# A hybrid block on one core: the first (linear) attention is reordered, its projection folded, its row scales moved

### Which function is being tuned?

```
def phi(z): return elu(z) + 1
q, k, v = split(layernorm(x) @ Wqkv.T)             # 16 heads of 8
kv    = sum_n phi(k)[n,h,d] * v[n,h,m]             # over all 2048 rows
k_sum = sum_n phi(k)[n,h,d]
out   = (phi(q) @ kv) / (phi(q) @ k_sum + 1e-6)    # per head
x = x + out @ Wproj.T + bproj                      # first attention
h = square(relu(layernorm(x) @ W_fc.T)); y = h @ W_proj.T
x = x + (spikes of y in 5 steps) / 5               # MLP
x = x + softmax(mask(rope(q) @ rope(k).T / sqrt(128))) @ v   # q, k, v from layernorm(x)
x = x + MLP(layernorm(x))
```

### What was edited?

Keys of all four groups are multiplied first, and queries partly behind them. The row scale of the first layer norm is taken out of the products. For groups 0 and 1 the raw rows are turned and the scale goes into the Exp and Relu (`UNSCALED = 2`), tile by tile. For groups 2 and 3 the rows are scaled before they are turned (`rx`), and all scaled rows stand in `vone` for the key sum. The mean goes into a centred weight `wa` (`centre-0`), and q and k come from one plain product each, without the split. V is not formed: the key sum is taken with the scaled rows, and the value weight is multiplied into the 128x128 sum afterwards (`kxt`, `kvm`). Its head blocks and the projection become one matrix (`diag`, `fold`). The normaliser is computed apart: for the first two units of two tiles by small matmuls (`den`), for the rest by a product on POOL and a sum on DVE (`z`, `rec`). The queries are divided (`qn`) before they are turned (`qT`), and one product `pr` gives the projected output. `ao`, `heads`, `at` are gone. All spike counts are made on DVE (`ON_DVE`: 5 of 5 for the first five jobs too), so `sign` and `count` are gone. The ones-matmuls go from 16 to 9, the first transfer of rows is cut in two, small tables are issued from SP, and the order lists of all engines are new, to the end of the kernel.

```diff
-WARM_UP = 16
-ON_DVE = [3, 3, 3, 3, 3, 5, 5, 5, 5, 5, 5]
+WARM_UP = 9
+ON_DVE = [5] * 11
+UNITS = MLP_JOBS[0]
+U = len(UNITS)
+EARLY = 2
+UNSCALED = 2
 "pe":
-turn-0-0 kv-0-0 turn-0-1 kv-0-1 q-0 kv-1-0 kv-1-1 turn-0-2 q-1 acc-0 turn-0-3 kv-2-0 kv-2-1 q-2 kv-3-0 kv-3-1 acc-1
-q-3 acc-2 acc-3 centre-1 ao-0 centre-2 ao-1 at-0 pr-0 at-1 turn-1-0 ao-2 f1-0-0 turn-1-1 f1-0-1 pr-1 f1-0-2 f1-0-3
+turn-0-0 centre-0 turn-0-1 kp-0 kp-1 turn-0-2 qp-0 kp-2 turn-0-3 qp-1 acc-0 kp-3 acc-1 qp-2 acc-2 eT acc-3 qp-3 ksb
+den-0 kxt den-1 kvm centre-1 centre-2 qT-0 fold pr-0 qT-1 qT-2 turn-1-0 pr-1 pr-2 f1-0-0 f1-0-1 qT-3 f1-0-2 f1-0-3
 "act":
-w_hi-0 hi-0-0 kv_exp-0-0 hi-0-1 kv_exp-0-1 q_exp-0 kv_exp-1-0 hi-0-2 kv_exp-1-1 q_exp-1 hi-0-3 kv_exp-2-0 kv_exp-2-1
+xa-0 wa-0 xa-1 ek-0 rk-0 rk-1 ek-1 eq-0 rq-0 ek-2 eq-1 ek-3 rq-1 rk-3 eq-2 rq-2 eT rq-3 eq-3 kxt w_hi-1 qT-0 fold
 "dve":
+stats-0-0 stats-0-1 stats-0-2 stats-0-3 rx-2 phik-0 wa-1 xa-2 rx-3 phik-1 xa-3 rk-2 phiq-0 phik-2 phik-3 phiq-1 phiq-2
+kx kd ks ksb rec-0 phiq-3 rec-1 diag rec-2 w_lo-1 qn-1 w_lo-2 x1-0 rec-3 lo-1-0 qn-3 stats-1-0 x1-1 sq-0-0 x1-2 sq-0-2
 "pool":
+centre rstd-0-0 rstd-0-1 rstd-0-2 rstd-0-3 rx-0 rx-1 bias-0 bias-1 bias-2 z-2 qn-0 z-3 qn-2 bias-3 z-4 sq-0-1 rstd-1-0
...
+        def exponentials(eng, kind, g):
...
+            for t in range(TG):
+                last = eng.activation(dst[:, C * t:C * t + C], product_bank(g)[:, C * t:C * t + C], ACT.Exp,
+                                      scale=rstd[:, 0, TG * g + t:TG * g + t + 1])
...
+        def weigh_queries(eng, u):
...
+            eng.tensor_tensor(ebuf[:, u % 2, 0:C * nt].rearrange("p (t c) -> p t c", c=C), q_rows(u),
+                              ksum[:].unsqueeze(1).to_broadcast([P, nt, C]), ALU.mult).then_inc(*one(done["z", u]))
+        def divide_queries(eng, u):
...
+            eng.tensor_tensor(
+                rbuf[:, u % 2, 0:C * nt].rearrange("p (t h d) -> p t h d", t=nt, d=HD),
+                q_rows(u).rearrange("p t (h d) -> p t h d", d=HD),
+                rec[:, u % 2, 0:HEADS * nt].rearrange("p (t h) -> p t h", t=nt).unsqueeze(3).to_broadcast(
+                    [P, nt, HEADS, HD]), ALU.mult).then_inc(*one(done["qn", u]))
...
+                elif step[0] in ("kp", "qp"):
...
+                    for t in range(TG):
+                        last = nc.tensor.matmul(bank[:, C * t:C * t + C], xa[:, g, C * t:C * t + C], wa[:, o:o + C],
+                                                start=True, stop=True)
...
+                elif step[0] == "den":
...
+                        last = nc.tensor.matmul(bank[:, HEADS * t:HEADS * t + HEADS], qe[:, P * t:P * t + P], ks[:],
+                                                start=True, stop=True)
...
+                elif step[0] == "kvm":
...
+                    nc.tensor.matmul(H0[:, 3 * C:4 * C], wa[:, 2 * C:3 * C], kxt[:], start=True,
+                                     stop=True).then_inc(kvm_ready, 1)
+                elif step[0] == "fold":
...
+                    nc.tensor.matmul(H0[:, 0:C], bdT[:], wp[:], start=True, stop=True).then_inc(fold_ready, 1)
...
                 elif step[0] == "pr":
...
+                        last = nc.tensor.matmul(bank[:, C * t:C * t + C], qphi[:, o:o + C], fold[:], start=True, stop=True)
```

More of the change, by code:

```diff
@@ L126 @@
[L126 to L130, removed]
@@ L157 @@
 """,
     "dve": """
[L159 to L163, removed]
@@ L364, in raw_used, with scale_rows @@
         def raw_used(eng):
-            eng.wait_ge(w_lo[0], 1)
+            eng.wait_ge(centred[0], 1)
             eng.wait_ge(w_lo[2], 1)
+        def scale_rows(eng, g):
+            eng.wait_ge(rstd_ready[0], g + 1)
+            if g == 0:
+                eng.wait_ge(x_half, 16)
+            eng.wait_ge(x_in[g], 16)
+            ts = slice(TG * g, TG * g + TG)
+            eng.tensor_tensor(vone[:, ts, 0:C], xs[:, ts, :], rstd[:, 0, ts].unsqueeze(2).to_broadcast([P, TG, C]),
+                              ALU.mult).then_inc(*one(done["rx", g]))
@@ new lines, in copy_rows, with copy_early, copy_weights, copy_sumsT @@
+        def copy_rows(eng, copy, g):
+            eng.wait_ge(x0T_ready, g + 1)
+            copy(xa[:, g, :], (MB, H1)[g % 2][:]).then_inc(*one(done["xa", g]))
+        def copy_early(eng, copy):
+            eng.wait_ge(eT_ready, 1)
+            copy(qe, O[:]).then_inc(*one(done["eT",]))
+        def copy_weights(eng, copy, k):
+            eng.wait_ge(centred[0], 1)
+            a, b = ((0, 2 * C), (2 * C, 3 * C))[k]
+            copy(wa[:, a:b], O[:, a:b]).then_inc(*one(done["wa", k]))
+        def copy_sumsT(eng, copy):
+            eng.wait_ge(kxt_ready, 1)
+            copy(kxt[:], H1[:, 0:C]).then_inc(*one(done["kxt",]))
@@ new lines, in copy_qT, with copy_ksum, copy_fold @@
+        def copy_qT(eng, copy, u):
+            eng.wait_ge(qnT_ready, u + 1)
+            t0, nt = UNITS[u]
+            copy(qphi[:, P * t0:P * (t0 + nt)], (O, MB)[u % 2][:, 0:P * nt]).then_inc(*one(done["qT", u]))
+        def copy_ksum(eng, copy):
+            eng.wait_ge(ksb_ready, 1)
+            copy(ksum[:], P0[:, 0:C]).then_inc(*one(done["ksb",]))
+        def copy_fold(eng, copy):
+            eng.wait_ge(fold_ready, 1)
+            copy(fold[:], H0[:, 0:C]).then_inc(*one(done["fold",]))
@@ new lines, in q_rows @@
+        def q_rows(u):
+            return phi[:, UNITS[u][0]:UNITS[u][0] + UNITS[u][1], 0, :]
+        def weigh_queries(eng, u):
+            eng.wait_ge(*done["ksb",])
+            eng.wait_ge(phik_ready, G)
+            eng.wait_ge(phiq_ready, UNITS[u][0] // TG + 1)
+            if u >= EARLY + 2:
+                eng.wait_ge(z_ready, u - EARLY - 1)
+            nt = UNITS[u][1]
+            eng.tensor_tensor(ebuf[:, u % 2, 0:C * nt].rearrange("p (t c) -> p t c", c=C), q_rows(u),
+                              ksum[:].unsqueeze(1).to_broadcast([P, nt, C]), ALU.mult).then_inc(*one(done["z", u]))
@@ new lines, in product_bank, with positive @@
+        def product_bank(g):
+            return (S0, S1, P0, P1)[g]
+        def positive(eng, kind, g):
+            eng.wait_ge(kp_ready if kind == "rk" else qp_ready, g + 1)
+            if g < UNSCALED:
+                eng.wait_ge(rstd_ready[0], g + 1)
+            if g >= 2:
+                eng.wait_ge(phik_ready if kind == "rk" else phiq_ready, g - 1)
+            return (rbuf[:, g % 2, :] if kind == "rk" else hid[:, 1, 2 + g % 2, :]), done[kind, g]
+        def exponentials(eng, kind, g):
+            eng.wait_ge(kp_ready if kind == "ek" else qp_ready, g + 1)
+            if g >= 2:
+                eng.wait_ge(phik_ready if kind == "ek" else phiq_ready, g - 1)
+            dst = ebuf[:, g % 2, :] if kind == "ek" else hid[:, 1, g % 2, :]
+            signal = ek_ready if kind == "ek" else eq_ready
+            if g >= UNSCALED:
+                eng.activation(dst, product_bank(g)[:], ACT.Exp).then_inc(signal, 1)
+                return
+            eng.wait_ge(rstd_ready[0], g + 1)
+            for t in range(TG):
+                last = eng.activation(dst[:, C * t:C * t + C], product_bank(g)[:, C * t:C * t + C], ACT.Exp,
+                                      scale=rstd[:, 0, TG * g + t:TG * g + t + 1])
+            last.then_inc(signal, 1)
@@ L487, in _ @@
                     g = step[1]
-                    pool.wait_ge(*done["norm", 0, g])
+                    pool.wait_ge(mom_ready[0], g + 1)
+                    pool.wait_ge(*done["rx", g])
+                    if g < UNSCALED:
+                        pool.wait_ge(x0T_ready, g + 1)
                     if g == 0:
@@ L941, in _ @@
                         centred[k], 1)
-                    reader[bank.name] = (w_lo[k], 1)
+                    reader[bank.name] = (w_lo[k], 1) if k else done["wa", 1]
+                elif step[0] == "turn" and step[1] == 0:
+                    g = step[2]
+                    bank = (MB, H1)[g % 2]
+                    if g < UNSCALED:
+                        if g == 0:
+                            pe.wait_ge(x_half, 16)
+                        pe.wait_ge(x_in[g], 16)
+                    else:
+                        pe.wait_ge(*done["rx", g])
+                    claim(bank)
+                    for t in range(TG * g, TG * g + TG):
+                        last = nc.tensor.transpose(bank[:, C * (t % TG):C * (t % TG) + C],
+                                                   xs[:, t, :] if g < UNSCALED else vone[:, t, 0:C], id_sb[:])
+                    last.then_inc(x0T_ready, 1)
+                    reader[bank.name] = done["xa", g]
                 elif step[0] == "turn":
@@ new lines, in _ @@
+                    bank = product_bank(g)
+                    o = C if step[0] == "kp" else 0
+                    pe.wait_ge(*done["xa", g])
+                    pe.wait_ge(*done["wa", 0])
+                    claim(bank)
+                    for t in range(TG):
+                        last = nc.tensor.matmul(bank[:, C * t:C * t + C], xa[:, g, C * t:C * t + C], wa[:, o:o + C],
```

(5 more changed lines are left out.)

514 lines of the change are left out of this document (284 added, 230 removed).

### Where does the old version spend its time?

One profiled execution on the slowest core, in us unless ns is written; L12 is line 12 of the kernel. 1 busy time (PEld: TensorE's weight loads), 2 busy tenths in 40 slices (PEclk: granted clock), 3 DMA queues, 4 the chain that ended last, 5 costly groups with the idle time before them and its releaser, 6 DMA issues.

```text
span 191.4 us, 3938 instructions
## 1 busy us (share of the span) xinstructions
PE 176.8 (92%) x1265; PEld 158.5 (83%) x1268; DVE 148.2 (77%) x465; ACT 115.2 (60%) x270; POOL 48.5 (25%) x74
## 2 busy tenths in 40 slices
PE   7569997999999989889999999999999999999971
PEld 2259986998979968878988999999989989999960
DVE  1888569878578987998997787595959399945984
ACT  2239962757858898767798583175657046755340
POOL 8861000757528040023207000640000200031020
PEclk9979999999999999999999999999999999999997
DMA  5990000000000110300000000000000001100100
GB/s 171 274 298 13 3 2 0 0 3 0 0 3 2 59 53 6 110 0 0 4 2 0 3 0 0 3 0 0 7 0 0 0 3 55 55 3 0 56 28 27
DMA packets 9825, 5.96 MB, mean 31 GB/s; under 512 B 447, under 2 KB 9422, under 8 KB 9806
## 3 DMA queue, kind: packets, MB, share of 16 engines
q1 hardware_dynamic: 9086, 5.25, 9.2%
q10 hardware_dynamic: 720, 0.47, 1.0%
HBM read 4.66 MB, written 1.05 MB: 30 GB/s over the span
## 4 chain that ended last, share of the span: by engine, by line
PE 52%; DVE 9%; issue 4%; ACT 2%; DVEq 0%; ACTq 0%
PE bank_o L1127 15%; PE bank_m L1054 8%; PE bank_p L1115 7%; PE bank_s L922 5%; PE bank_s L924 5%; PE bank_s L923 4%; PE bank_h L922 2%; PE bank_h L924 2%; PE bank_h L923 2%; DVE rot L825 1%; PE bank_m L954 1%; PE bank_p L1090 1%; DVE stat L695 1%; PE bank_h L1035 1%; DVE ql L848 1%
## 5 line engine op out<-in xcount | busy, mean ns | idle before, releaser
L1127 PE MATMUL bank_o<-vone,pt 128*128 128x128 f32 x272 | 34.9, 274 | 0.0
L1127 PEld LDWEIGHTS bank_o<-vone,pt 128*128 128x128 f32 x272 | 33.4, 191 | 0.9
L1054 PE MATMUL bank_m<-wd,hid 128*128 128x128 f32 x256 | 32.3, 276 | 1.0 <-DVE hid L841 0.9
L1054 PEld LDWEIGHTS bank_m<-wd,hid 128*128 128x128 f32 x256 | 30.6, 192 | 2.0 <-DVE hid L841 1.3
L616 ACT ACTIVATE relu<-bank_h 128x512 f32<-128x512 f32 (+2 forms) x44 | 20.7, 484 | 10.4 <-PE bank_h L924 6.8
L684 ACT COPY pt<-bank_p 128x512 f32<-128x512 f32 (+3 forms) x29 | 15.0, 521 | 13.5 <-PE bank_p L1115 12.3
L476 POOL TENSOR_SCALAR veps<-mom 128x4 f32<-128x4 f32 (+2 forms) x19 | 5.2, 275 | 64.0 <-DVE mom L699 63.8
L804 DVE SCALAR_TENSOR_TENSOR spiked<-y,spiked 128x512 bf16<-128x512 f32 (+2 forms) x34 | 18.0, 529 | 0.6
L516 POOL TENSOR_TENSOR hid<-relu 128x512 f32<-128x512 f32 (+2 forms) x11 | 9.1, 843 | 36.3 <-ACT relu L616 36.3
L922 PE MATMUL bank_s<-kh,qh 128*128 128x512 f32 (+3 forms) x43 | 17.6, 410 | 0.3 <-DVE kl L848 0.2
L695 DVE BATCH_NORM_STATS2 stat<-xs 128x6 f32<-128x128 f32 x64 | 14.1, 280 | 3.5 <-DMA xs<-in_x 3.3
(11 more groups left out here) (146 smaller groups left out, 423.6 us busy)
## 6 DMA issues: line engine op xcount, KB each, us to landing
xs<-in_x SPq DMA_DIRECT2D x4, 256.0 KB, 5.2
cos_sb<-in_cos SPq DMA_DIRECT2D x4, 256.0 KB, 4.7
sin_sb<-in_sin SPq DMA_DIRECT2D x4, 256.0 KB, 5.4
out_x<-xs SPq DMA_DIRECT2D x3, 256.0 KB, 2.3
mask_sb<-in_mask SPq DMA_DIRECT2D x1, 320.0 KB, 8.0
w_fc_sb<-in_w_fc SPq DMA_DIRECT2D x1, 256.0 KB, 7.7
wd<-in_w_down SPq DMA_DIRECT2D x1, 256.0 KB, 7.8
hid<-in_w_qkv ACTq DMA_DIRECT2D x1, 192.0 KB, 3.6
```

Source lines behind the costliest of these rows:

```text
L1054: last = nc.tensor.matmul(MB[:, C * t:C * t + C], hid[:, j % 2, m, P * t:P * t + P], wd[:, m, :], start=(m == 0), stop=(m == M - 1))
L1127: last = nc.tensor.matmul(O[:, C * (i % TG):C * (i % TG) + C], pt[:, n % 3, P * b:P * b + P], v[:, k, :], start=(k == 0), stop=(k == i))
```

### How fast was the old version?

| | |
|---|---|
| time, median of 3 runs | 193.72 us (193.69 to 195.14) |
| profiled execution: span, first to last instruction (its own time is not given apart from it) | 191.4 us |
| mean granted TensorE clock | 0.985 |
| PE busy | 176.8 us (92%) |
| PEld busy | 158.5 us (83%) |
| DVE busy | 148.2 us (77%) |
| ACT busy | 115.2 us (60%) |
| POOL busy | 48.5 us (25%) |

### What was expected?

PE was taken to set the time, busy 176.8 of 191.4 us. An earlier first MLP matmul (6), less PE work (3.5) and DVE's added steps (-2) gave 7.5 us gained: 186.2 us, range 181.5 to 190.5.

### Faster or slower?

The kernel now needs 1.4% more time.

| | before | after |
|---|---|---|
| time, median (the comparison's own runs of before) | 193.70 us, 4 runs | 196.63 us, 4 runs (196.57 to 196.72) |
| ratio, 95% interval | | 1.0139 [1.0091, 1.0187] |
| profiled execution: time / span | not given / 191.4 us | 196.72 / 194.9 us |
| mean granted TensorE clock | 0.985 | 0.983 |
| busy PE / DVE / ACT / POOL | 176.8 / 148.2 / 115.2 / 48.5 us | 174.4 / 162.0 / 106.0 / 65.4 us |

A ratio is taken from the fast runs of both kernels in one comparison, a median from all its runs; the kernel before took 191.6 to 195.7 us over all comparisons.

What follows compares the result with a forecast made beforehand.

Steps and rivals of the forecast that it cites:

- Products 2 us earlier, key sum done at about 23: Start of the kernel: raw rows turned before any statistics start products 2 us earlier; key sum done at about 23, not 26.4.
- From the key sum to the first MLP matmul in 5.5 us, so 6 us earlier at 28.5: Folded chain behind the key sum: as many steps, each 128 columns wide; first MLP matmul at about 28.5 instead of 34.8.
- PE's idle time lies nearly all before 34 us: Whole kernel: PE busy 176.8 of 191.4 us, nearly all its idle time before 34 us, ahead of the first MLP matmul.
- An early start is carried through, one for one: Behind the first MLP matmul: the 6 us gained there counted in full in the sum 6 + 3.5 - 2.
- 3 to 4 us of PE work gone behind that point: Behind the first MLP matmul, where PE is full: ao products (one group) and count products (some 3 us) go.
- Spike steps on DVE at -2 us, softened by the heads that DVE no longer does: DVE, 9.27 of 10 us busy: ten more spike steps, 5 to 6 us; about 7 us less before without heads; 2 us off.
- My sentence on the slower outcome: DVE sets the pace from 45 to 80 us, ACT's tile-wise calls eat the early start: about 196.5 us; slower had 0.07.

### Why was the forecast wrong?

The forecast was 186.2 us, 7.5 us gained; measured were 196.63 us, 2.9 lost. The main cause of the loss is that the ten further spike steps on DVE lie on the path: put by themselves into an order that was otherwise left alone they cost 2.0 to 4.0 us. The gain that was to pay for them, 6 us at the first matmul of the MLP, was 0.3 us in the profiled executions; that is the largest error of the forecast. Term by term:

- **Products 2 us earlier, key sum done at about 23: held.** The first product came 3.4 us earlier (6.81 instead of 10.20), the key sum ended at 22.6.
- **From the key sum to the first MLP matmul in 5.5 us, so 6 us earlier at 28.5: this step failed, and it is the largest.** It took 12 us and the matmul stood at 34.45 (33.34 in an execution in which the clock did not fall). I had read the folded chain by its matmuls (128 columns each, 0.3 to 0.7 us) and not by its hops: key sum to DVE, turn, ACT copy, product, DVE cut, fold, ACT copy, projection, residual, turn, split, with three normalisers on DVE and POOL between them. In the fastest version, with the old order behind this stretch, it still takes 9.6 us (22.4 to 31.99). The rest was the order in the kernel as changed: the turn of query unit 1 needed its division on DVE and the bank that the centred weights held until DVE had taken them, and on DVE both stood behind another unit's normaliser. PE idled 2.06 us, and its clock fell behind it. Another bank and the division moved ahead on DVE gave 1.8 us back to the end of the kernel.
- **PE's idle time lies nearly all before 34 us: it didn't.** Of 14.6 us, 6.5 lay there, 2.6 between there and the last 10 us, and 5.5 in the last 10, so a gain of 6 us at the head asked for nearly all of the idle time there, or for work of PE's own to go. In the fastest version PE still idles 6.4 us there; the 2.8 us that it gains come from 2.7 us less work.
- **An early start is carried through, one for one: held once the way was clear.** With the old order behind the new attention, one fill on POOL moved back and the second unit's start moved ahead, the first matmul 2.8 us earlier gave 2.7 us at the 21st and 2.6 at the last; the time was 191.47 us, 0.9885 [0.9834, 0.9936], the fastest measured. Without those two moves 2.7 us at the first matmul were gone by 62 us.
- **3 to 4 us of PE work gone behind that point: failed in size.** Behind the first MLP matmul PE is busy 147.9 us instead of 148.5, 0.6 us less. I had added up the busy times of the groups that go, 3 us of it for the counts; taking the counts out alone lowered PE's busy time there by 0.9 us in the kernel before and by 1.7 in the fastest version. Why it is so much less than the groups' own figures is not shown. Of PE's 2.4 us less in all, 1.8 lie ahead of that point.
- **Spike steps on DVE at -2 us, softened by the heads that DVE no longer does: too small.** Signs and counts replaced by DVE steps alone cost 4.0 us in the kernel before, and beside the new attention 2.0 to 3.4 us by the times and 2.6 behind the first MLP matmul in the trace. The lower price beside the new attention may be the heads' doing; that was not tested. I read 9.27 of 10 us busy and still took the extra steps at less than half of their length. The forecast also took them at their old length: in the changed kernel all 44 spike steps together take 29.3 us, and 23.8 in the fastest version with the same 44 steps put in.
- **My sentence on the slower outcome** (DVE sets the pace from 45 to 80 us, and ACT's calls of one tile each eat the early start) gave about 196.5 us, at 7 in 100; its sum, 193.7 + 6 - 3, is 196.7. That this is close to the measured 196.63 us is partly luck. Its first half is what happened from 60 us on: DVE 19.23 of 20 us busy between 60 and 80, PE 17.76. Its second half is not: ACT's busy time fell from 115.2 to 106.0 us, and there was no early start to eat.

As a chain of versions, each against the kernel before in its own comparison, by ratios and by medians: the new attention with the old order behind it 0.9885 (-2.2 us; -2.4 by the medians); with the spike steps all on DVE 1.0058 (+3.4; +2.0); with the new order of everything behind 1.0059 (0.0; +1.6); with the bank claim, the late division and the clock behind them, the kernel as changed, 1.0139 (+1.5; +1.8). The signs of three steps agree in both; whether the new order behind costs anything isn't settled.

What stays open is POOL's part. With 13 unused POOL products of 128x512 the kernel before took 11.3 us longer, with 13 fills that read nothing 0.3: POOL's reads stretch DVE's steps. In the changed kernel DVE's steps beside POOL are some 11 us longer in sum than in the kernel before (2.5 to 13.7), but no run took POOL's reads away alone. Moving eleven squares from POOL to ACT took 4.1 us off the spike steps, and the time rose by 1.3 us; leaving the normaliser products out won 2.9 us, with DVE's sums gone too. How much of the two main terms is this stretching isn't settled.

### What carries over to other kernels?

Price a dependent chain by its hops from engine to engine and by what else stands in those engines' lists, not by the width of its matmuls; the same stretch before the change, 8.4 us from the key sum's end to the first MLP matmul, would have been a nearer estimate of the new chain (9.6 us at best) than 5.5. Don't expect an engine that is 93% busy in its stretch to absorb more: ten spike steps, 5.8 us by their lengths when little runs beside them, cost 2.0 to 4.0 us net of the work on PE and ACT that they replaced. When a rewrite loses, put its parts on the old order one at a time and follow one kind of step through the trace: a constant lead shows at a glance where time was won and where one fill or one bank claim gives it away. And look at a second execution before you take such a lead to a tenth of a us: the same lists reached the first MLP matmul at 34.76 and 35.94 us.

### What did the hardware show that I had not expected?

- POOL instructions that read SBUF stretch DVE instructions with two SBUF operands (128x512: 0.65 to 1.63 us; 128x1024: 1.22 to 1.84 and 2.29), and fills on POOL do not; in time 11.3 against 0.3 us. An addition on 128x64 with one SBUF operand seems to be stretched too: 0.74 and 0.99 us in the changed kernel beside POOL's products, 0.19 us where POOL was idle.
- The granted clock was 0.66 on average from 30 to 35 us, so partly on its level of 1.2 GHz, in the changed kernel, which left PE idle for 2.06 us just ahead. It was 1.00 there with an idle time of 1.19 us, and also in one execution with the same idle time, 2.07 us: of six profiled executions with this gap the clock fell in five. In a version with the steps up to the first MLP matmuls reordered it was 0.52 from 40 to 45 us, behind a wait of 2.9 us. Where the clock fell the gap cost more than its own length: the projection of eight matmuls behind it took 1.91 us instead of 1.06, and the first MLP matmul came 1.1 us later (34.45 against 33.34).
